# A gated cross-attention and sparse-FFN layer on one core: the order of all five engines' work placed anew, with the same banks and operations

## The chip, the core and the metric

The kernel runs on one core of a Trainium2 chip. A core has a matrix engine (TensorE, PE in the rows), VectorE (DVE), ScalarE (ACT), GpSimd (POOL) and SyncE (SP), which only starts transfers here. Each engine works through its own list in order, and a semaphore holds it back until another engine or a transfer has got far enough. The metric is device time of one execution in microseconds (us), smaller is better; a version is judged by the median of several runs.

## The reference

```python
x = x + tanh(g_xattn) * xattn(layernorm(x), ctx, Wq, Wk, Wv, Wskip)   # x 16x64x512, ctx 16x64x128
x = x + tanh(g_ffn) * ffn(layernorm(x), c1_w, c2_w, w1, w2t)
# xattn, for each of 16 batches: softmax((Wq u)^T (Wk c) / 8) applied to Wv c, plus Wskip u
# ffn, for each of 1024 rows xf: inter = xf @ c1_w.T @ c2_w.T     (rank 16, 1792 wide)
#   in each block of 32 the first largest entry of inter names one of 32 columns of w1 and w2t
#   h = relu(chosen rows of w1 times xf); out = sum of h times the chosen rows of w2t
```

The kernel does the FFN densely: it computes all 1792 products, and a 0/1 mask keeps the first largest of each block.

## The kernel before

Two batches make a tile of 128 rows; the 8 tiles go in 4 pairs. To keep precision with fast matmuls every operand is split in a rounded part and a rest (`_high` on ACT, `_low` on POOL or DVE), and a product takes three matmuls: high by high, high by low, low by high (`three_passes`).

The order in time is written out by hand, five lists of calls of small functions, one list per engine. There is a first stage (tiles 0 and 1 up to the FFN), then the first pair (the FFN of tiles 0 and 1, with the attention of tiles 2, 3 and part of 4 in between), both written call by call, and a loop `for p in range(1, NP)`, whose body does the FFN of pair p and the attention of tiles a = 2p+2 and b = 2p+3 and starts tile a+2.

The steps by name:

- On PE: `G_product`, `A0`, `v0`, `AV(t)` (key and value products), `energy(t)` (12 matmuls of 256 columns), `turn_probs(t, half)` (transposes of the probabilities), `xattn(t)` (9 matmuls of 512 columns), `turn_xf(t)`, `low_rank(t)`, `inter(t, g)` (one group of inter), `HT(p, s)` (w1 by xf, one of 7 steps of a pair, 24 matmuls of 256 columns), `down(p, s)` (12 matmuls of 512 columns). `keep_busy(n)` issues n products of constants whose result nobody reads, 36 in all.
- On ACT: `G_high`, `ctx_high`, `WT_high`, `AV_high`, `exps(t, half)`, `PT_high`, `xfT_high`, `t_high`, `relu(p, s)`, `hT_high(p, s)`, the layernorm of later tiles (`mean`, `centre`, `norm1`, `up_high`), and the high parts of w1, w2, c1, c2 (`w1_high(k)` and so on, 14 chunks k of 128 rows).
- On DVE: `x_stats_step`, `x_up`, `up0_low`, `row_max`, `inv_sums`, `PT_low`, `AV_low(t)`, `x2_step(t)` (first residual and its statistics, the last of which is a one-element operation, L985), `xf_step`, `xfT_low`, `t_low`, `find_max(t, g)` and `scan(t, g)` (together `choose`: block maxima, equality, and the first of each block), `mask(p, s)`, `w1_low(8)` to `w1_low(13)`, `result(t)`.
- On POOL: `x_rstd_step`, `ctx_low`, `up_low`, `normalise(t, half)` (exponentials by their inverse sum), `rstd1_step`, `rstd2_step`, `mean1`, `w1_low(0)` to `w1_low(7)`, `w2_low(k)`, `c1_low`, `c2_low`, `hT_low(p, s)`.
- SP loads x, ctx, w1, w2, c1, c2 in a fixed order, turns the masks with transposing transfers, and stores the result. Its list doesn't change.

What holds PE back: `energy(t)` needs `AV_low(t)`, `up_low(t)` and, from t = 3, `xfT_low(t - 1)`; `turn_probs` needs `normalise`; `xattn` needs both `PT_low`; `HT(p, s)` needs `mask(p, s - 2)`; `down(p, s)` needs `hT_low(p, s)`; `inter(t, 0)` needs `t_low(t)`. The first `HT` stands in PE's list behind `inter(1, 0)`.

Of the kernel before, what the change touches and what calls it, by code (L numbers as in the profile page):

```python
# [1546 lines left out]
```

## Time and profile before

| | us |
|---|---|
| median of 3 timed runs | 241.94 (241.7 to 242.92) |
| the profiled execution | 241.27 |
| its span, from the first to the last instruction | 239.5 |
| PE busy | 226.4 |
| DVE busy | 168.9 |
| ACT busy | 118.3 |
| POOL busy | 116.1 |

The profiled execution is a run of its own, a little below the median. Its span leaves out what lies around the instructions, 1.8 us. Busy times overlap, so they don't add up to the span. PE's matmuls are pipelined and their ends are modelled: in a dense stretch the distance between two starts tells more than a duration. The granted clock is that of TensorE, 1.00 for its full 2.4 GHz and 0.50 for 1.2 GHz.

### The profile page before, as it was taken

The page shows a single profiled execution, that of the slowest core. Times are in us where ns is not written, and L with a number is a line of the kernel's source. Part 1 is how long each engine was busy: PE and PEld are TensorE (multiplying, and loading weights), DVE is VectorE, ACT ScalarE, POOL GpSimd, SP SyncE. Part 2 cuts the span into 40 slices and gives each one's busy share as a digit, 9 for nine tenths or more (in the row PEclk, how much of TensorE's full clock was granted, in tenths as well). Part 3 has the DMA queues.
Part 4 walks back from the last instruction along what each step waited for, and adds up shares of the span by engine and source line. Part 5 has one row for each costly group of instructions (what it writes and reads, how often), then busy time and mean ns, then how long its engine had stood idle before and what let it go on. Part 6 is the DMA issues. An engine that isn't in the chain of part 4 may idle for free.

```text
span 239.5 us, 3995 instructions
## 1 busy us (share of the span) xinstructions
PE 226.4 (95%) x1452; PEld 198.6 (83%) x1452; DVE 168.9 (71%) x298; ACT 118.3 (49%) x336; POOL 116.1 (48%) x137
## 2 busy tenths in 40 slices
...
DMA packets 20931, 17.19 MB, mean 72 GB/s; under 512 B 16176, under 2 KB 16816, under 8 KB 20912
## 3 DMA queue, kind: packets, MB, share of 16 engines
...
q10 hardware_dynamic: 432, 0.26, 0.4%
q14 instruction: 8, 0.07, 0.1%
HBM read 11.17 MB, written 2.10 MB: 55 GB/s over the span
## 4 chain that ended last, share of the span: by engine, by line
PE 84%; DVE 7%; ACT 2%; POOL 2%; DMA 2%; issue 1%; ACTq 0%
PE ffn L336 10%; PE ffn L338 10%; PE ffn L337 10%; PE HT L336 10%; PE HT L337 10%; PE HT L338 10%; PE att L336 3%; PE att L338 3%; PE att L337 3%; PE att L1270 3%; PE in L1323 2%; DMA WT_raw<-in_WvsT 2%; PE in L1307 2%; PE att L1282 1%; PE att L1287 1%
## 5 line engine op out<-in xcount | busy, mean ns | idle before, releaser
L336 PE MATMUL HT<-xfT,w1T_hi 128*128 128x256 f32 x224 | 62.9, 281 | 0.0
L337 PE MATMUL HT<-xfT,w1T_hi 128*128 128x256 f32 x224 | 62.6, 280 | 0.0
L338 PE MATMUL HT<-xfT,w1T_lo 128*128 128x256 f32 x224 | 62.6, 279 | 0.0
L496 POOL TENSOR_TENSOR hT_lo<-h,hT_hi 128x512 fp32r<-128x512 f32 x28 | 36.2, 1294 | 48.1 <-ACT hT_hi L710 48.1
L336 PE MATMUL ffn<-w_hi,hT_hi 128*128 128x512 f32 (+1 forms) x112 | 43.3, 387 | 0.0
L338 PE MATMUL ffn<-w_hi,hT_lo 128*128 128x512 f32 (+1 forms) x112 | 42.6, 380 | 0.0
L336 PEld LDWEIGHTS HT<-xfT,w1T_hi 128*128 128x128 f32 x224 | 42.1, 188 | 0.6 <-DVE h L1041 0.2
L337 PE MATMUL ffn<-w_lo,hT_hi 128*128 128x512 f32 (+1 forms) x112 | 42.5, 380 | 0.0
L337 PEld LDWEIGHTS HT<-xfT,w1T_hi 128*128 128x128 f32 x224 | 42.0, 188 | 0.6
L338 PEld LDWEIGHTS HT<-xfT,w1T_lo 128*128 128x128 f32 x224 | 42.0, 188 | 0.0
L1026 DVE TENSOR_TENSOR_SCAN first<-doubling,in 128x512 bf16<-128x512 bf16 (+1 forms) x32 | 34.7, 1084 | 0.9
L710 ACT ACTIVATE hT_hi<-h 128x512 fp32r<-128x512 f32 x28 | 17.7, 632 | 28.4 <-DVE h L1041 19.5
L1015 DVE TENSOR_REDUCE blk_max<-in 128x16 f32<-128x512 f32 (+1 forms) x32 | 19.7, 616 | 13.1 <-PE in L1323 13.0
L463 POOL TENSOR_TENSOR probs<-probs,inv_sum 128x512 f32<-128x512 f32 x14 | 14.6, 1041 | 27.9 <-DVE inv_sum L966 27.9
L678 ACT ACTIVATE probs<-att,neg_max 128x128 f32<-128x128 f32 x56 | 19.8, 372 | 16.7 <-DVE neg_max L960 16.6
L701 ACT ACTIVATE HT<-HT 128x512 f32<-128x512 f32 x28 | 16.3, 589 | 20.6 <-PE HT L338 20.6
L1041 DVE SCALAR_TENSOR_TENSOR h<-firstT,HT 128x512 f32<-128x512 bf16 x28 | 18.9, 677 | 10.3 <-ACT HT L701 6.3
L338 PEld LDWEIGHTS ffn<-w_hi,hT_lo 128*128 128x128 f32 x112 | 21.0, 188 | 4.3
L337 PEld LDWEIGHTS ffn<-w_lo,hT_hi 128*128 128x128 f32 x112 | 21.1, 188 | 3.7
L336 PEld LDWEIGHTS ffn<-w_hi,hT_hi 128*128 128x128 f32 x112 | 21.1, 188 | 3.5
L1017 DVE TENSOR_TENSOR in<-in,blk_max 128x512 f32<-128x512 f32 (+1 forms) x32 | 20.2, 633 | 1.1
L490 POOL TENSOR_TENSOR w_lo<-w_raw,w_hi 128x512 fp32r<-128x512 f32 x14 | 19.2, 1386 | 1.9 <-ACT w_hi L718 1.9
...
## 6 DMA issues: line engine op xcount, KB each, us to landing
...
w_raw<-in_w SPq DMA_DIRECT2D x7, 512.0 KB, 14.4
...
firstT<-first SPq DMA_TRANSPOSE x32, 2.3
```

Of the source, the lines that this page charges most:

```text
L336: nc.tensor.matmul(ps, lhs_hi, rhs_hi, start=start, stop=False)
L337: nc.tensor.matmul(ps, lhs_hi, rhs_lo, start=False, stop=False)
L338: return nc.tensor.matmul(ps, lhs_lo, rhs_hi, start=False, stop=stop)
L490: nc.gpsimd.tensor_tensor(w2_lo[:, k, :], w2_raw[:, k, :], w2_hi[:, k, :].bitcast(f32), ALU.subtract).then_inc(w2_lo_ready, 1)
L496: nc.gpsimd.tensor_tensor(hT_lo[:, m % 2, :], h[:, m % 2, :], hT_hi[:, m % 2, :].bitcast(f32), ALU.subtract).then_inc(hT_lo_ready, 1)
L678: last = nc.scalar.activation(probs(t)[:, j, b, :], e_ps(t, half)[:, at:at + M], ACT.Exp, bias=neg_max[:, t % 2, col:col + 1], accum_out=r ...
L701: nc.scalar.activation(HT_ps[m % 2][:], HT_ps[m % 2][:], ACT.Relu).then_inc(relu_ready, 1)
L710: nc.scalar.activation(hT_hi[:, m % 2, :], h[:, m % 2, :], ACT.Copy).then_inc(hT_hi_ready, 1)
L1015: nc.vector.tensor_reduce(blk_max[:, 0:w // BLK], blocks, AX.X, ALU.max).then_inc(blk_max_ready, 1)
L1017: nc.vector.tensor_tensor(blocks, blocks, blk_max[:, 0:w // BLK].unsqueeze(2).to_broadcast([P, w // BLK, BLK]), ALU.is_equal).then_inc(is_ ...
L1026: nc.vector.tensor_tensor_scan(first[:, n % FIRSTS, 0:w], doubling[:, 0:w], in_ps[n % 2][:, 0:w], 0.0, ALU.mult, ALU.add).then_inc(first_r ...
L1041: nc.vector.scalar_tensor_tensor(h[:, m % 2, :], flat(firstT[:, 2 * s:2 * s + 2, :]), 1.0, HT_ps[m % 2][:], ALU.is_equal, ALU.mult).then_i ...
```

## The change

The lists of POOL, ACT, DVE and PE are reordered in the first stage, in the first pair and in the loop body; SP's is as it was, as are the functions' operations and the banks. One function changes: `find_max` writes the block maxima alternately to two halves of `blk_max` (with a wait for its own operation two choices earlier), so that a second `find_max` may stand ahead of the `scan` of the first. The number of `keep_busy` products stays 36; three of them go ahead of `G_product`, and four go from before `low_rank(1)` to behind `AV(2)`. Indentation is cut in the diff.

```diff
-blk_max = sb("blk_max", [P, GW // BLK])
+blk_max = sb("blk_max", [P, 2, GW // BLK])
...
 identity()
+zero_t()
+x_rstd_step(0)
 WT_low()
-x_rstd_step(0)
+ctx_low(1)
 x_rstd_step(1)
-ctx_low(1)
 w1_high(2)
 w1_high(3)
 up_low(1)
 w1_low(0)
 normalise(0, 0)
 normalise(0, 1)
+normalise(1, 0)
 w1_low(1)
+normalise(1, 1)
 w1_low(2)
-normalise(1, 0)
-normalise(1, 1)
-w1_low(3)
-zero_t()
+c1_low()
 rstd2_step(0)
-w1_low(4)
-c1_low()
+mean1(2)
 c2_low(0)
 rstd2_step(1)
-mean1(2)
+rstd1_step(2)
 ctx_low(2)
+w1_low(3)
+w1_low(4)
+c2_low(1)
+up_low(2)
 w1_low(5)
+w2_low(0)
 w1_low(6)
-rstd1_step(2)
-c2_low(1)
+w2_low(1)
+c2_low(2)
+w2_low(2)
+mean1(3)
+normalise(2, 0)
 w1_low(7)
-mean1(3)
-up_low(2)
+normalise(2, 1)
+hT_low(0, 0)
+hT_low(0, 1)
+rstd1_step(3)
+w2_low(3)
+w2_low(4)
 ctx_low(3)
-w2_low(0)
-normalise(2, 0)
-w2_low(1)
-normalise(2, 1)
-w2_low(2)
-c2_low(2)
-rstd1_step(3)
-hT_low(0, 0)
-w2_low(3)
 rstd2_step(2)
-hT_low(0, 1)
-w2_low(4)
 w2_low(5)
+c2_low(3)
+up_low(3)
 w2_low(6)
-up_low(3)
 hT_low(0, 2)
+w2_low(7)
 hT_low(0, 3)
 normalise(3, 0)
 normalise(3, 1)
-w2_low(7)
 w2_low(8)
...
     if p < NP - 1:
         normalise(a, 0)
+        normalise(a, 1)
     hT_low(p, 0)
     if p < NP - 1:
-        normalise(a, 1)
+        mean1(b)
+    hT_low(p, 1)
+    if p < NP - 1:
+        rstd1_step(b)
         ctx_low(b)
-        mean1(b)
-        rstd1_step(b)
-    hT_low(p, 1)
-    hT_low(p, 2)
-    if p < NP - 1:
-        rstd2_step(a)
+        up_low(b)
     if a + 2 < TILES:
         mean1(a + 2)
     if p < NP - 1:
-        up_low(b)
+        rstd2_step(a)
+    hT_low(p, 2)
+    if a + 2 < TILES:
+        ctx_low(a + 2)
+    hT_low(p, 3)
+    if p < NP - 1:
+        normalise(b, 0)
+        normalise(b, 1)
     if a + 2 < TILES:
         rstd1_step(a + 2)
-    if p < NP - 1:
-        normalise(b, 0)
...
-WT_high()
+tanh_table()
 G_high()
 ctx_high(0)
+WT_high()
 ctx_high(1)
 A0_high()
+up_high(0)
 w1_high(0)
-up_high(0)
-tanh_table()
+w1_high(1)
 v0_high()
-w1_high(1)
+AV_high(1)
+c1_high()
 up_high(1)
-AV_high(1)
 exps(0, 0)
 exps(0, 1)
 exps(1, 0)
 PT_high(0, 0)
+PT_high(0, 1)
 tanh_gates()
-PT_high(0, 1)
 exps(1, 1)
-ctx_high(2)
-w1_high(4)
-w1_high(5)
 PT_high(1, 0)
 PT_high(1, 1)
+mean(2)
+w1_high(4)
+w2_high(0)
 c2_high(0)
-c1_high()
+ctx_high(2)
+centre(2)
+c2_high(1)
+xfT_high(0)
+xfT_high(1)
+t_high(0)
+w1_high(5)
 w1_high(6)
+norm1(2)
+t_high(1)
+w2_high(1)
+up_high(2)
+c2_high(2)
+w2_high(2)
+AV_high(2)
 w1_high(7)
-mean(2)
-xfT_high(0)
-t_high(0)
-xfT_high(1)
+w1_high(8)
 ctx_high(3)
-c2_high(1)
-t_high(1)
-centre(2)
-norm1(2)
+w2_high(3)
 mean(3)
-AV_high(2)
-up_high(2)
-w2_high(0)
-c2_high(2)
+w2_high(4)
 relu(0, 0)
-w2_high(1)
-w2_high(2)
+w1_high(9)
+relu(0, 1)
 hT_high(0, 0)
 exps(2, 0)
+exps(2, 1)
+hT_high(0, 1)
 centre(3)
-exps(2, 1)
-w1_high(8)
+relu(0, 2)
+w2_high(5)
+w2_high(6)
 PT_high(2, 0)
 PT_high(2, 1)
-relu(0, 1)
-w2_high(3)
-relu(0, 2)
-w1_high(9)
+w2_high(7)
 w1_high(10)
-hT_high(0, 1)
+w1_high(11)
+c2_high(3)
+relu(0, 3)
 AV_high(3)
-relu(0, 3)
...
+AV_high(4)
+norm1(4)
+up_high(4)
 relu(0, 6)
-norm1(4)
-AV_high(4)
-w2_high(12)
 xfT_high(3)
+w2_high(13)
 hT_high(0, 6)
-up_high(4)
-w2_high(13)
 t_high(3)
 exps(4, 0)
+exps(4, 1)
 relu(1, 0)
-exps(4, 1)
 for p in range(1, NP):
...
     hT_high(p, 1)
     if p < NP - 1:
+        PT_high(a, 1)
         centre(b)
         norm1(b)
     if a + 2 < TILES:
         mean(a + 2)
+    if p < NP - 1:
+        up_high(b)
+    relu(p, 2)
+    relu(p, 3)
+    if p < NP - 1:
+        xfT_high(a)
     hT_high(p, 2)
-    relu(p, 3)
-    if p < NP - 1:
-        xfT_high(a)
+    if p < NP - 1:
         AV_high(b)
-        up_high(b)
     if a + 2 < TILES:
         centre(a + 2)
-        norm1(a + 2)
-    if p < NP - 1:
-        exps(b, 0)
-    hT_high(p, 3)
-    if p < NP - 1:
-        exps(b, 1)
+    if p < NP - 1:
         t_high(a)
     relu(p, 4)
-    relu(p, 5)
-    if p < NP - 1:
+    if a + 2 < TILES:
+        ctx_high(a + 2)
+    hT_high(p, 3)
+    if p < NP - 1:
+        exps(b, 0)
+        exps(b, 1)
         PT_high(b, 0)
         PT_high(b, 1)
+    relu(p, 5)
+    if a + 2 < TILES:
+        norm1(a + 2)
+        up_high(a + 2)
     hT_high(p, 4)
-    if a + 2 < TILES:
-        ctx_high(a + 2)
     hT_high(p, 5)
+    if p < NP - 1:
...
     dve.wait_ge(inter_done, n + 1)
+    if n >= 2:
+
+        dve.wait_ge(is_max_ready, n - 1)
     blocks = in_ps[n % 2][:, 0:w].rearrange("p (b i) -> p b i", i=BLK)
-    nc.vector.tensor_reduce(blk_max[:, 0:w // BLK], blocks, AX.X, ALU.max).then_inc(blk_max_ready, 1)
+    maxima = blk_max[:, n % 2, 0:w // BLK]
+    nc.vector.tensor_reduce(maxima, blocks, AX.X, ALU.max).then_inc(blk_max_ready, 1)
     dve.wait_ge(blk_max_ready, n + 1)
-    nc.vector.tensor_tensor(blocks, blocks, blk_max[:, 0:w // BLK].unsqueeze(2).to_broadcast([P, w // BLK, BLK]),
+    nc.vector.tensor_tensor(blocks, blocks, maxima.unsqueeze(2).to_broadcast([P, w // BLK, BLK]),
                             ALU.is_equal).then_inc(is_max_ready, 1)
...
+x_up(1)
 v0_low()
-x_up(1)
 row_max(0, 0)
+AV_low(1)
 row_max(0, 1)
-AV_low(1)
 inv_sums(0, 0)
 row_max(1, 0)
 inv_sums(0, 1)
+inv_sums(1, 0)
 row_max(1, 1)
 PT_low(0, 0)
 PT_low(0, 1)
-inv_sums(1, 0)
 inv_sums(1, 1)
+PT_low(1, 0)
 x2_step(0)
-PT_low(1, 0)
 PT_low(1, 1)
 xf_step(0)
 x2_step(1)
+xf_step(1)
 xfT_low(0)
-xf_step(1)
+xfT_low(1)
 t_low(0)
-xfT_low(1)
 find_max(0, 0)
 t_low(1)
 scan(0, 0)
 mask(0, 0)
 row_max(2, 0)
 row_max(2, 1)
+mask(0, 1)
 inv_sums(2, 0)
 choose(0, 1)
 inv_sums(2, 1)
+choose(1, 1)
 PT_low(2, 0)
 PT_low(2, 1)
-mask(0, 1)
+w1_low(8)
+find_max(0, 2)
 x2_step(2)
-choose(1, 1)
+mask(0, 2)
+scan(0, 2)
+mask(0, 3)
 xf_step(2)
-w1_low(8)
 w1_low(9)
-mask(0, 2)
-mask(0, 3)
+w1_low(10)
 AV_low(3)
 xfT_low(2)
-find_max(0, 2)
-scan(0, 2)
+find_max(1, 2)
+scan(1, 2)
 row_max(3, 0)
 row_max(3, 1)
-w1_low(10)
 w1_low(11)
 w1_low(12)
+t_low(2)
 inv_sums(3, 0)
-find_max(1, 2)
 inv_sums(3, 1)
-scan(1, 2)
-t_low(2)
-w1_low(13)
+mask(0, 4)
+choose(0, 3)
+find_max(1, 3)
 PT_low(3, 0)
-mask(0, 4)
...
 t_low(3)
-find_max(2, 0)
-scan(2, 0)
 find_max(3, 0)
-scan(3, 0)
 row_max(4, 0)
+row_max(4, 1)
 result(0)
 result(1)
-row_max(4, 1)
+scan(3, 0)
 for p in range(1, NP):
     a, b = 2 * p + 2, 2 * p + 3
-    mask(p, 0)
     if p < NP - 1:
...
+    mask(p, 0)
     choose(2 * p, 1)
     mask(p, 1)
-    choose(2 * p + 1, 1)
     if p < NP - 1:
         PT_low(a, 0)
         PT_low(a, 1)
+    choose(2 * p + 1, 1)
+    if p < NP - 1:
+        x2_step(a)
+    mask(p, 2)
+    if p < NP - 1:
+        xf_step(a)
     find_max(2 * p, 2)
     scan(2 * p, 2)
-    mask(p, 2)
-    if p < NP - 1:
-        x2_step(a)
-        xf_step(a)
-    find_max(2 * p + 1, 2)
-    mask(p, 3)
     if p < NP - 1:
         xfT_low(a)
         AV_low(b)
...
-        row_max(b, 1)
         inv_sums(b, 0)
         inv_sums(b, 1)
-        t_low(a)
+        PT_low(b, 0)
+    choose(2 * p, 3)
     mask(p, 4)
-    if p < NP - 1:
-        PT_low(b, 0)
+    mask(p, 5)
+    if p < NP - 1:
         PT_low(b, 1)
-    choose(2 * p, 3)
-    mask(p, 5)
     find_max(2 * p + 1, 3)
+    if p < NP - 1:
+        find_max(a, 0)
+        x2_step(b)
     scan(2 * p + 1, 3)
     if p < NP - 1:
-        x2_step(b)
         xf_step(b)
-        find_max(a, 0)
         xfT_low(b)
     mask(p, 6)
     if p < NP - 1:
...
+keep_busy(3)
 G_product()
-keep_busy(3)
+keep_busy(2)
 A0()
 v0()
 AV(1)
 energy(0)
-keep_busy(2)
+keep_busy(4)
 energy(1)
-keep_busy(4)
+keep_busy(5)
 turn_probs(0, 0)
 turn_probs(0, 1)
-keep_busy(5)
+turn_probs(1, 0)
 xattn(0)
-turn_probs(1, 0)
 turn_probs(1, 1)
+xattn(1)
 keep_busy(4)
-xattn(1)
 turn_xf(0)
 keep_busy(4)
 keep_busy(4)
+turn_xf(1)
 low_rank(0)
-turn_xf(1)
+inter(0, 0)
+low_rank(1)
 AV(2)
-inter(0, 0)
 keep_busy(4)
-low_rank(1)
 inter(1, 0)
 HT(0, 0)
 HT(0, 1)
 energy(2)
 inter(0, 1)
 HT(0, 2)
+turn_probs(2, 0)
 inter(1, 1)
-turn_probs(2, 0)
+HT(0, 3)
 turn_probs(2, 1)
+inter(0, 2)
+inter(1, 2)
 xattn(2)
-inter(0, 2)
-HT(0, 3)
+down(0, 0)
 AV(3)
-down(0, 0)
 down(0, 1)
 turn_xf(2)
 HT(0, 4)
 energy(3)
 low_rank(2)
-inter(1, 2)
 down(0, 2)
 HT(0, 5)
+inter(0, 3)
+inter(1, 3)
 turn_probs(3, 0)
 turn_probs(3, 1)
 down(0, 3)
...
 HT(1, 1)
 for p in range(1, NP):
     a, b = 2 * p + 2, 2 * p + 3
+    if p < NP - 1:
+        turn_probs(a, 0)
     inter(2 * p, 1)
     inter(2 * p + 1, 1)
     HT(p, 2)
     if p < NP - 1:
-        turn_probs(a, 0)
-    inter(2 * p, 2)
-    if p < NP - 1:
         turn_probs(a, 1)
     down(p, 0)
-    inter(2 * p + 1, 2)
     if p < NP - 1:
         xattn(a)
+    inter(2 * p, 2)
     HT(p, 3)
     down(p, 1)
...
         low_rank(a)
+    inter(2 * p + 1, 2)
+    if p < NP - 1:
         energy(b)
+    down(p, 2)
     HT(p, 5)
-    down(p, 2)
-    inter(2 * p, 3)
     if p < NP - 1:
         turn_probs(b, 0)
         turn_probs(b, 1)
+    inter(2 * p, 3)
     down(p, 3)
-    if p < NP - 1:
+    inter(2 * p + 1, 3)
+    if p < NP - 1:
+        inter(a, 0)
         xattn(b)
-    inter(2 * p + 1, 3)
-    if p < NP - 1:
-        inter(a, 0)
     HT(p, 6)
     down(p, 4)
     if p < NP - 1:
         turn_xf(b)
     down(p, 5)
+    if a + 2 < TILES:
+        AV(a + 2)
     if p < NP - 1:
         low_rank(b)
         HT(p + 1, 0)
         inter(b, 0)
     if a + 2 < TILES:
-        AV(a + 2)
+        energy(a + 2)
     down(p, 6)
-    if a + 2 < TILES:
-        energy(a + 2)
     if p < NP - 1:
         HT(p + 1, 1)
```

## Rows read from the trace of the kernel before

**Rows 1.** The page, part 1: busy us, share of the span, instructions.

```profile
PE 226.4 (95%) x1452; PEld 198.6 (83%) x1452; DVE 168.9 (71%) x298; ACT 118.3 (49%) x336; POOL 116.1 (48%) x137
```

**Rows 2.** Busy times by stage: stage, length, PE, PEld, DVE, ACT, POOL, granted clock, DMA.

```profile
0.00:34.00 34.00, 26.78 (x130) 17.73 (x131) 21.34 (x48) 21.62 (x71) 25.29 (x39) 0.95 0.85 330
34.00:66.00 32.00, 28.96 (x202) 26.18 (x202) 26.93 (x45) 22.54 (x59) 25.99 (x27) 1.00 0.08 17
66.00:236.00 170.00, 169.93 (x1118) 154.17 (x1117) 119.59 (x205) 74.13 (x208) 64.83 (x71) 1.00 0.13 29
```

**Rows 3.** The waits of PE: who waited for whom, us, times, longest.

```profile
PE att L1270 <- POOL probs L463: 2.0, 1, 2.0
...
PE att L336 <- DVE v_parts L955: 0.5, 1, 0.5
...
PE att L336 <- issue: 0.5, 1, 0.5
```

**Rows 4.** Timeline of PE: start, us, line, operation, tiles [idle time before, releaser].

```profile
1.65 2.74 PE L1227 MATMUL HT<-doubling 128*128 128x512 bf16 x6 [1.65 <-DVE doubling L918]
4.87 0.80 PE L1373 MATMUL HT<-Wkq_raw 128*128 128x128 f32 x2 [0.48 <-DMA Wkq_raw<-in_Wkq]
...
9.10 0.34 PE L336 MATMUL in<-ctx_parts,G_hi 128*128 128x128 f32 x1 [1.42 <-POOL ctx_parts L444]
...
34.06 0.28 PE L336 MATMUL HT<-xfT,w1T_hi 128*128 128x256 f32 x1
...
39.60 0.28 PE L338 MATMUL HT<-xfT,w1T_lo 128*128 128x256 f32 x1
...
83.76 0.44 PE L1323 MATMUL in<-c2T,t_parts 128*128 128x512 f32 x1
84.28 0.66 PE L1293 MATMUL att<-ident,xf 128*128 128x128 f32 x4
```

**Rows 5.** Timeline of POOL.

```profile
17.53 2.52 POOL L475 TENSOR_TENSOR w1T_lo<-w_raw,w1T_hi 128x512 fp32r<-128x512 f32 x2
20.00 2.05 POOL L463 TENSOR_TENSOR h<-h,inv_sum 128x512 f32<-128x512 f32 x2
...
56.84 3.40 POOL L490 TENSOR_TENSOR w_lo<-w_raw,w_hi 128x512 fp32r<-128x512 f32 x2 [1.19 <-ACT w_hi L718]
```

**Rows 6.** Timeline of DVE.

```profile
23.41 1.28 DVE L971 TENSOR_TENSOR hT_lo<-ffn,hT_hi 128x512 fp32r<-128x512 f32 x2
...
26.54 0.75 DVE L978 SCALAR_TENSOR_TENSOR rows<-ffn,tanh_g,rows 128x512 f32<-128x512 f32 x1 [0.74 <-PE ffn L1287]
...
38.44 0.59 DVE L935 TENSOR_TENSOR A_parts<-att,A_parts 64x128 fp32r<-64x128 f32 x2 [0.94 <-ACT v_parts L664]
...
39.98 0.29 DVE L955 TENSOR_TENSOR v_parts<-att,v_parts 128x128 fp32r<-128x128 f32 x1
...
52.54 1.22 DVE L985 TENSOR_TENSOR var<-mv,eps 128x1 f32<-128x1 f32 x1
...
66.31 1.88 DVE L1007 TENSOR_TENSOR w1T_lo<-w_raw,w1T_hi 128x512 fp32r<-128x512 f32 x3
...
71.43 1.44 DVE L1007 TENSOR_TENSOR w1T_lo<-w_raw,w1T_hi 128x512 fp32r<-128x512 f32 x1
```

**Rows 7.** Busy times of two short stretches, columns as in rows 2.

```profile
9.20:12.50 3.30, 3.30 (x16) 3.27 (x17) 2.23 (x4) 2.21 (x7) 2.25 (x3) 0.51 1.04 427
12.70:16.20 3.50, 2.36 (x17) 1.78 (x17) 2.10 (x7) 2.91 (x16) 2.60 (x3) 1.00 1.03 412
```

**Rows 8.** Groups by line, of POOL and of ACT: busy us, mean ns | idle before.

```profile
L496 POOL TENSOR_TENSOR hT_lo<-h,hT_hi 128x512 fp32r<-128x512 f32 x28 | 36.2, 1294 | 48.1 <-ACT hT_hi L710 48.1
...
L739 ACT ACT_TABLE_LOAD x1 | 1.3, 1283 | 2.1 <-issue 2.1
```

**Rows 9.** The transfers issued at L375, the seven loads of w2.

```profile
L375 SPq DMA_DIRECT2D w_raw<-in_w x7: 432/628/1469, 8.9 to 13.4; - x7
...
DMA to landing us min/median/max: 12.3/14.4/16.4
```

More of the change, by code:

```diff
@@ L558, in _ @@
             normalise(3, 1)
-            w2_low(7)
             w2_low(8)
-            c2_low(3)
+            w2_low(9)
+            hT_low(0, 4)
+            w2_low(10)
+            mean1(4)
+            w2_low(11)
             ctx_low(4)
-            hT_low(0, 4)
-            mean1(4)
-            w2_low(9)
+            w2_low(12)
             rstd1_step(4)
-            w2_low(10)
-            w2_low(11)
+            rstd2_step(3)
             hT_low(0, 5)
-            rstd2_step(3)
             up_low(4)
-            w2_low(12)
             w2_low(13)
@@ L805, in _ @@
             PT_high(2, 0)
             PT_high(2, 1)
-            relu(0, 1)
-            w2_high(3)
-            relu(0, 2)
-            w1_high(9)
+            w2_high(7)
             w1_high(10)
-            hT_high(0, 1)
+            w1_high(11)
+            c2_high(3)
+            relu(0, 3)
             AV_high(3)
-            relu(0, 3)
+            hT_high(0, 2)
+            w2_high(8)
+            w2_high(9)
             norm1(3)
-            w2_high(4)
-            w1_high(11)
+            w1_high(12)
@@ L818, in _ @@
             up_high(3)
-            w2_high(5)
-            hT_high(0, 2)
-            w2_high(6)
-            w1_high(12)
             xfT_high(2)
+            ctx_high(4)
             hT_high(0, 3)
+            t_high(2)
             exps(3, 0)
-            t_high(2)
-            c2_high(3)
             exps(3, 1)
             relu(0, 4)
-            w2_high(7)
             w1_high(13)
-            ctx_high(4)
-            w2_high(8)
+            hT_high(0, 4)
+            w2_high(10)
+            relu(0, 5)
@@ L834, in _ @@
             PT_high(3, 0)
-            w2_high(9)
             PT_high(3, 1)
-            w2_high(10)
-            hT_high(0, 4)
-            relu(0, 5)
+            w2_high(11)
+            w2_high(12)
+            hT_high(0, 5)
             mean(4)
-            w2_high(11)
             centre(4)
-            hT_high(0, 5)
+            AV_high(4)
+            norm1(4)
+            up_high(4)
             relu(0, 6)
-            norm1(4)
-            AV_high(4)
-            w2_high(12)
             xfT_high(3)
+            w2_high(13)
@@ L849, in _ @@
             hT_high(0, 6)
[L850 to L851 removed]
             t_high(3)
             exps(4, 0)
+            exps(4, 1)
             relu(1, 0)
[L855 removed]
             for p in range(1, NP):
                 a, b = 2 * p + 2, 2 * p + 3
+                if p < NP - 1:
+                    mean(b)
                 hT_high(p, 0)
@@ L861, in _ @@
                 if p < NP - 1:
-                    mean(b)
                     PT_high(a, 0)
-                    PT_high(a, 1)
-                relu(p, 2)
-                if p < NP - 1:
                     ctx_high(b)
@@ L873, in _ @@
                     mean(a + 2)
-                hT_high(p, 2)
+                if p < NP - 1:
+                    up_high(b)
+                relu(p, 2)
                 relu(p, 3)
@@ L908, in _ @@
                 if p < NP - 1:
+                    t_high(b)
                     relu(p + 1, 0)
@@ L1184, in _ @@
                     AV_low(b)
+                mask(p, 3)
+                if p < NP - 1:
                     row_max(b, 0)
+                    t_low(a)
+                    row_max(b, 1)
+                find_max(2 * p + 1, 2)
                 scan(2 * p + 1, 2)
                 if p < NP - 1:
-                    row_max(b, 1)
                     inv_sums(b, 0)
                     inv_sums(b, 1)
-                    t_low(a)
+                    PT_low(b, 0)
+                choose(2 * p, 3)
                 mask(p, 4)
+                mask(p, 5)
                 if p < NP - 1:
-                    PT_low(b, 0)
                     PT_low(b, 1)
-                choose(2 * p, 3)
-                mask(p, 5)
                 find_max(2 * p + 1, 3)
+                if p < NP - 1:
+                    find_max(a, 0)
+                    x2_step(b)
                 scan(2 * p + 1, 3)
                 if p < NP - 1:
-                    x2_step(b)
                     xf_step(b)
-                    find_max(a, 0)
                     xfT_low(b)
@@ L1207, in _ @@
                     scan(a, 0)
-                    t_low(b)
-                    find_max(b, 0)
                 if a + 2 < TILES:
@@ L1212, in _ @@
                 if p < NP - 1:
+                    t_low(b)
+                    find_max(b, 0)
                     scan(b, 0)
@@ L1436, in _ @@
             down(0, 3)
-            inter(0, 3)
+            xattn(3)
             HT(0, 6)
-            inter(1, 3)
-            xattn(3)
+            inter(2, 0)
+            AV(4)
             down(0, 4)
-            AV(4)
-            inter(2, 0)
             turn_xf(3)
@@ L1446, in _ @@
             low_rank(3)
+            energy(4)
+            inter(3, 0)
+            down(0, 6)
             HT(1, 0)
-            inter(3, 0)
-            energy(4)
-            down(0, 6)
             HT(1, 1)
```

26 lines of the change are left out of this document (11 added, 15 removed).

## Prediction, made before the changed kernel ran

> **What bounds the kernel now.** I read the page's list of busy times first: PE 226.4 us of 239.5, DVE 168.9, the others about half [rows 1]. Then the busy times by stage, because a mean hides where PE still waits: of the 34 us until the first HT product PE is busy 26.78 (and part of that is the 36 `keep_busy` products), in the first pair of tiles, 34 to 66, it misses 3.04, and from 66 to 236 only 0.07 [rows 2]. So the loop has nothing to give; it can only lose. What an order can win lies in the first stage, whose end is the start of HT(0,0) at 34.06, and in the 3.04 us of the first pair, which PE's list of waits names: 2.0 for normalised probabilities, 0.5 for `AV_low(2)`, 0.5 that ends with `up_low(3)` [rows 3]. PE's useful work after 34.06 is the same on both sides, so
>
> time after = time before + (shift of the first HT product) + (change of PE's waits after it).
>
> Matmuls of 256 columns start every 0.118 us (48 from 34.06 to 39.60, first and last row), so one HT step is 2.83 us, and a 512-column one takes twice that: `down`, twelve of them, 2.8, `xattn`, nine, 2.1 [rows 4].
>
> **First stage.** Before, tile 1 sets the end. `xattn(1)` waits for `PT_low(1, .)`, which comes at 23.41 on DVE, behind `x2_step(0)`; and tile 1's probabilities are normalised only at 20.00 to 22.05, as POOL first does `w1_low(1)` and `(2)`, 17.53 to 20.05 [rows 5, 6]. From 26.5, the end of `xattn(1)` (DVE goes on at 26.54), to HT(0,0) it is 7.5 us of x2, statistics, rstd, xf, two turns and `low_rank` [rows 4, 6].
>
> After, with the same durations:
> - G. Nine instead of six `keep_busy` stand ahead of `G_product`; three of them cost 0.43 each at the low clock of the start, from 1.65 [rows 4], so G comes at 5.5 (1.65 and nine times 0.43) instead of 4.87, +0.6. What is queued behind it: `G_low` on DVE, then `ctx0_low`, `x_stats_step(1)`, `x_up(0)`, `up0_low`, for which energy(0) waits. `up_high(0)`, now ahead of `w1_high(0)`, gives 0.5 of it back. energy(0) starts at 10.4 as before, between 10.2 and 10.8.
> - `ctx_low(1)` no longer stands behind `x_rstd_step(1)`, so AV(1) leaves the path at 8.1 (9.10 before, when PE stood idle for it [rows 4]). Then came 3.3 us at a granted clock of 0.51, practically the 1.2 GHz level, through AV(1) and energy(0); after 12.7 it is 1.00 [rows 7]. PE will again stand idle ahead of energy(0), about 1.6 us; I cannot tell whether the clock falls. It matters little: POOL is the next bound. `up_low(1)` ends at 13.2 and `w1_low(0)`, 1.26 like the others [rows 5], at 14.5.
> - Then `normalise(0, 0)`, `(0, 1)`, `(1, 0)` in a row, 1.0 each (two took 2.05 [rows 5]): 15.5, 16.5, 17.5. PE turns them, `xattn(0)` runs 18.1 to 20.5. ACT's exponentials of tile 1's second half follow its `PT_high(0, 1)` and end at 19.3; `normalise(1, 1)` ends at 20.5 instead of 22.05. `PT_high(1, 1)` copies until 21.9, `PT_low(1, 1)` on DVE, behind `x2_step(0)`, ends at 23.4, and `xattn(1)` ends at 24.0 instead of 26.5: -2.5.
> - From there the tail gets longer by 0.6: inter(0, 0) now stands ahead of `low_rank(1)`, which waits with it for `t_low(0)`; and `t_high(1)` stands behind two `w1_high` and `norm1(2)` on ACT, 1.8 us. The four `keep_busy` moved behind AV(2) hide in that wait. HT(0,0) at 26.5 - 2.5 + 7.5 + 0.6 = 32.1: **-1.95**. Bounds: -2.5 if the tail stays 7.5, -0.9 if G's 0.6 and 0.5 of a low clock come through whole.
>
> `w2_high(0)` is moved on ACT from behind `up_high(2)` to about 23, ahead of `xfT_high(0)`; its transfer, issued at 8.9 and 12.3 to 16.4 us on the way [rows 9], is there at 21.2 if the first is the quickest, so I cost it at nothing; at 25.3 it would cost 2.2. The Tanh as ACT's first function costs nothing: one table load of 1283 ns serves all functions of the run [rows 8], and it stays under the wait for G.
>
> **First pair.** DVE and POOL are the narrow engines here. Following the new orders from 32.1: HT(0,0), HT(0,1) and energy(2) start without a wait, since `AV_low(2)` ends at 37.3, before HT(0,1) does (the 0.5 of [rows 3] goes). turn_probs(2, 0) is put off by one HT step, but `normalise(2, 0)` now has three more POOL operations of 1.3 ahead of it and ends at 42.5: PE waits 0.35. turn_probs(2, 1) is put behind HT(0,3), which hides `normalise(2, 1)` at 45: the 2.0 goes. xattn(2) waits 0.25 for `PT_low(2, 0)`, which stands behind `choose(1, 1)`. energy(3) is where the wait comes back: DVE does `mask(0, 3)`, `xf_step(2)`, `w1_low(9)`, `w1_low(10)`, `AV_low(3)` (1.85, from 38.44 to 40.27 for tile 2 [rows 6]), `xfT_low(2)` until 60.6, PE is there at 58.9: 1.7. turn_probs(3, 1) waits 0.35 for POOL. Sum 2.65. The before had 3.0 named, and 0.7 more in handovers and in ends that the page models longer than the start pitch [rows 2 to 4]: 3.75 - 2.65 = **-1.1**. Bounds: -2.6 if DVE is 1.5 quicker (`w1_low` 0.6 each when POOL is quiet, 1.2 to 1.4 when not [rows 6]), +0.9 if it is 2 slower.
>
> Here a rule speaks against the change. A DVE operation on one element took 1.22 us at 52.54, as long as the POOL subtractions of that time; six `w1_low` took 0.63 to 1.44 [rows 6]. The Trainium skill, SBUF — State Buffer, on the shared port pair of VectorE and GpSimd, says that the pair is an exclusive lock held for a whole instruction, and the loser stands still. By that rule each of the three `w1_low` now ahead of `AV_low(3)` waits out a POOL subtraction, and the term would be near 0 instead of -1.1 (by rows, the second rival below). The rows bear the rule out where both engines are busy; my 1.25 for each `w1_low` has that in it already.
>
> **Loop.** turn_xf(3) starts at 84.28, 0.3 after the 512-column product ahead of it has run its 0.24 from 83.76 [rows 4]; after, `xf_step(3)` ends at 80 and PE is there at 81: **-0.3**. In the loop's new order the cover is thin in a few places: energy(b) needs `AV_high(b)` on ACT (an estimate: three pieces of DVE's 0.29 [rows 6], behind `xfT_high(a)` and `hT_high(p, 2)`) and `AV_low(b)` on DVE (1.85), some 3.95 in all from turn_xf(a), under AV(b), HT(p, 4), `low_rank(a)` and one inter, also 3.95; `hT_low(p, 4)` (1.29 [rows 8]) follows `up_high(a + 2)`, which waits for xattn(b): 2.75 under HT(p, 6)'s 2.83; turn_probs(a, 0), now first in the body, has 0.2 over its POOL operation. I take 0.15 at two places: **+0.3**, with bounds of 0 and +1.5 (0.25 at three places in two bodies). The operand of `find_max` that gets a second buffer only lifts a wait of DVE on itself; I cost it at nothing, as DVE waits for its own operation before it anyway.
>
> **Sum.** -1.95 - 1.1 - 0.3 + 0.3 = -3.05. The profiled run took 241.27 (span 239.5 and 1.8 around it), so 238.2 there; the median of the timed runs is 0.67 above it, 241.94, so 238.9.
>
> **Rivals.**
> - *The clock falls once more.* After `low_rank(0)` PE stands nearly idle for 1.3 us, where four `keep_busy` stood before. A stretch like that of [rows 7] on HT work costs half of its 3.3 us, 1.7: 240.6. For it: the fall came after 1.42 us of idling [rows 4]. Against: from 34 on all waits, up to 2.0, left the clock at 1.00 [rows 2, 3].
> - *The pair takes it back.* DVE is late by 2 at energy(3), since its `w1_low` and one-element operations take their longest [rows 6] or `choose(1, 1)` is late: 241.94 - 1.95 + 0.9 = 240.9, no change that can be measured. For it: the pair's last wait is thin already. Against: three `w1_low` in 1.88 where POOL was quiet.
> - *POOL becomes the bound, slower.* From `rstd2_step(1)` at 26.5 POOL has twelve operations without a pause until `normalise(2, 0)`; I put them at 1.29. Where DVE was busy beside it two took 3.40 [rows 5], 1.7 each. Ten at 1.7 make it 4.4 later, and turn_probs(2, 0), then inter(1, 1), `choose(1, 1)`, `PT_low(2, 0)` and xattn(2) stand behind it: 238.9 + 4.4 = 243.3. It decides from a mean of 1.7 on. Against: the mean of `hT_low` is 1.29 [rows 8].
>
> **Chances.** Forecast 0.60 (its own range 237.4 to 240.4), clock 0.14, pair 0.15, POOL 0.11. About 0.5%, 1.2 us, is what a measurement of this kernel can tell from no change: faster below 240.7, slower above 243.2. The forecast, most of the clock's case and a little of the pair's are faster: 0.72; same 0.17; slower 0.11. Range 237.4 to 242.2: above it lies POOL's case, below it the best bounds of stage and pair together.
>
> **What would show it.** HT(0,0) at 32.1 (31.5 to 33.2) and `xattn(1)`'s end at 24.0; PE's list of waits without the 2.0 at turn_probs(2, 1), with 1 to 2 us at energy(3) for DVE; `normalise(2, 0)` ending near 42.5; PE without gaps from 70 to 232. Wrong if HT(0,0) comes after 33.2, if POOL's line to `normalise(2, 0)` takes over 18 us, or if PE's waits after 66 pass 1 us.

## The result, and the profile after

The changed kernel takes 236.05 us (median of 4 timed runs, 234.75 to 236.3) against 241.82 for the kernel before on the same chip: ratio 0.9743, 95% interval 0.9701 to 0.9784, 5.8 us faster. That is below the range on record. The profiled execution took 234.75 us with a span of 232.9, the fastest of its runs: its mean granted clock was 1.000; in its four other runs it was 0.993, as in the profile before, and they took 235.6 to 236.3.

Part 1 of the page, the busy times by stage and the whole list of PE's waits of the changed kernel, as in [rows 1 to 3]:

```profile
PE 223.3 (96%) x1452; PEld 196.4 (84%) x1452; DVE 167.0 (72%) x298; ACT 118.0 (51%) x336; POOL 114.6 (49%) x137
```

```profile
0.00:34.00 34.00, 27.45 (x150) 18.12 (x151) 22.49 (x50) 25.59 (x80) 26.08 (x43) 1.00 0.87 330
34.00:66.00 32.00, 31.61 (x221) 28.99 (x220) 28.78 (x53) 25.05 (x75) 27.44 (x28) 1.00 0.13 26
```

```profile
PE HT L1235 <- DVE doubling L917: 1.6, 1, 1.6
PE att L336 <- DVE up_parts L1071: 1.1, 1, 1.1
PE in L1331 <- DVE t_parts L1001: 1.0, 1, 1.0
PE ffn L336 <- POOL xfT L456: 1.0, 1, 1.0
PE ffn L1278 <- POOL h L463: 0.7, 1, 0.7
PE att L336 <- DVE ctx_parts L1062: 0.5, 1, 0.5
PE att L1278 <- POOL probs L463: 0.4, 1, 0.4
PE in L336 <- POOL WT L448: 0.2, 1, 0.2
PE ffn L1301 <- DVE xf L990: 0.2, 1, 0.2
```

From 34 to 66 PE misses 0.39 us where it missed 3.04 [rows 2]; the 2.0 of [rows 3] is gone, 0.4 stays (turn_probs(2,0)), and no wait of energy(3) is in the list at all. All the others lie ahead of HT(0,0). Its timeline of PE, lines that answer to [rows 4]: G, energy(0), the first HT product, and the end of HT(0,4) with energy(3) right behind it.

```profile
4.91 0.38 PE L1381 MATMUL HT<-Wkq_raw 128*128 128x128 f32 x2
...
9.34 0.35 PE L336 MATMUL att<-A_parts,up_parts 128*128 128x256 f32 x1 [1.07 <-DVE up_parts L1071]
...
31.84 0.28 PE L336 MATMUL HT<-xfT,w1T_hi 128*128 128x256 f32 x1
...
58.01 0.28 PE L338 MATMUL HT<-xfT,w1T_lo 128*128 128x256 f32 x1
58.13 0.36 PE L336 MATMUL att<-A_parts,up_parts 128*128 128x256 f32 x1
```

HT(0,0) starts 2.22 us earlier (34.06 to 31.84); PE's last product ends 6.54 earlier (236.77 to 230.23). So 4.3 us came behind the first HT product, where 1.1 were forecast. Summed over PE's timeline, each start less the start pitch of the product before it, the gaps from HT(0,0) to HT(1,2) fall from 3.88 to 0.48 us. Such sums move by some 0.5 us with the pitch one takes. A measure without a pitch: from HT(0,0) to HT(1,2) PE takes 64.56 us before and 60.67 in e4_no_loop below, which issues the same products in between.

### The profile page after: what moved, and what is told of

Same layout as the page of the kernel before. It is cut to its first block, busy times and chain, and to the rows that moved or that the text cites. A ratio compares the mean times of both kernels' runs of the same rounds, so it can differ in the third digit from the quotient of the medians.

```text
span 232.9 us, 4025 instructions
## 1 busy us (share of the span) xinstructions
PE 223.3 (96%) x1452; PEld 196.4 (84%) x1452; DVE 167.0 (72%) x298; ACT 118.0 (51%) x336; POOL 114.6 (49%) x137
## 4 chain that ended last, share of the span: by engine, by line
PE 86%; POOL 6%; ACT 4%; DVE 3%; issue 1%
PE ffn L336 11%; PE ffn L338 11%; PE ffn L337 11%; PE HT L336 10%; PE HT L338 10%; PE HT L337 10%; PE att L336 3%; PE in L1331 3%; PE att L338 2%; PE att L337 2%; PE att L1278 2%; POOL w_lo L490 2%; PE in L1315 2%; PE HT L1235 1%; PE att L1295 1%; PE att L1290 1%
## 5 line engine op out<-in xcount | busy, mean ns | idle before, releaser
L700 ACT ACTIVATE HT<-HT 128x512 f32<-128x512 f32 x28 | 16.4, 585 | 24.9 <-PE HT L338 24.8
L490 POOL TENSOR_TENSOR w_lo<-w_raw,w_hi 128x512 fp32r<-128x512 f32 x14 | 18.3, 1310 | 0.8 <-ACT w_hi L717 0.8
```

The lines of the kernel that those rows point to most:

```text
L490: nc.gpsimd.tensor_tensor(w2_lo[:, k, :], w2_raw[:, k, :], w2_hi[:, k, :].bitcast(f32), ALU.subtract).then_inc(w2_lo_ready, 1)
L700: nc.scalar.activation(HT_ps[m % 2][:], HT_ps[m % 2][:], ACT.Relu).then_inc(relu_ready, 1)
```

## The experiments

The kernels ran in four groups, each beside runs of the kernel before on its own chip; ratios are to those. The granted clock of a run moves the time too, so I also compare means of the runs at a clock of 0.991 to 0.994: the kernel before 241.44 (27 runs), the changed kernel 236.03 (7 runs). The clock depends in part on the order itself, so such a pair of means is a help and not a proof.

**The four first cuts.** The lists were cut behind tile 1's first small products and joined from the old and the new order; all carry the new `find_max`. The pair alone, cut at the same names (e2_pair), has no time: its lists wait for each other in a circle. The 2.0 us that the first expectation puts at energy(3) is that of turn_probs(2,1).

```diff
 # e1_stage: new order up to here, then the old; POOL's cut, ACT's list
 rstd2_step(1)        # POOL: behind it w1_low(3), w1_low(4), ctx_low(2), w1_low(5), w1_low(6), rstd1_step(2)
 norm1(2)             # ACT: waits for rstd1_step(2) ...
 t_high(1)            # ... and inter(1,0) for this
 # e3_loop: first stage and pair old, loop new; e4_no_loop: the reverse
```

> All four engines follow the new order up to the end of tile 1's first small products (PE's inter(1,0)) and then the old order; the loop is the old one. Theory A (the stage is worth its 2.2 us of the first HT, and what comes after is a separate gain of the pair's order): first HT at about 32, time 1.5 to 2.2 us under the kernel before, 239.6 to 240.3 us, with TensorE's waits in the first pair still near 3 us, among them the 2.0 us one at energy(3). Rival B (the pair's waits vanish only because the stage is done earlier): the waits behind the first HT fall under 1 us here too and the time is near 236.5 us. Rival C (the two must be changed together): the time stays within 1 us of the kernel before.

> The old first stage and first pair, the new loop. Theory A: the loop had 0.3 us of TensorE's waits to give, so 241.3 to 241.9 us. Rival D (part of the unexplained gain is the loop's): 1 us or more under the kernel before.

> The new first stage and first pair, the old loop. Theory A: 0 to 0.4 us above the changed kernel, 236.0 to 236.5 us. Rival D: 1 us or more above it, 237 us or later, with TensorE's waits in the loop that the changed kernel does not have.

e3_loop: 242.36 against 242.67, 0.9993 (0.9957 to 1.0029). e4_no_loop: 234.9, 0.971 (0.9668 to 0.9751), and at a clock of 1.000 234.76 (4 runs) where the changed kernel has 234.75 and 235.18. No gain of the loop's new order can be seen either way. e1_stage: 1.0051 (1.0019 to 1.0082), at 0.993 243.6 (2 runs), a cut that went wrong and says why: `norm1(2)` on ACT stood ahead of `t_high(1)` while POOL's `rstd1_step(2)`, which it waits for, came only at 35.4, behind four `w1_low` and a `ctx_low` of the old list. ACT's and PE's timelines of it, in a run with a mean clock of 0.965:

```profile
36.02 0.72 ACT L640 ACTIVATE up<-centred,rstd 128x512 f32<-128x512 f32 x1 [3.14 <-POOL rstd L440]
```

```profile
37.70 0.80 PE L1327 MATMUL in<-c2T,t_parts 128*128 128x512 f32 x1 [3.28 <-DVE t_parts L1002]
```

The lists hang together across engines; a stage can't be cut at one name. None of the three theories is decided by this run.

**The two halves, cut so that they fit, and the whole.**

```diff
 # e1b_stage: as e1_stage, POOL's cut moved
 rstd2_step(1)
+rstd1_step(2)        # still new order; from here the old one
 # e2b_pair: old order up to tile 1's inter(1,0) (POOL: up to ctx_low(2)), then the new pair, old loop
```

> The first stage alone once more, with POOL's list cut behind rstd1_step(2), so that ACT's norm1(2) no longer holds up t_high(1): HT(0,0) is to start at 31.8 to 32.3 as in the changed kernel; from there every engine follows the old order, and the loop is the old one. Theory A (stage and pair are separate gains): 2 us under the kernel before at the same clock, with TensorE's waits behind HT(0,0) still 3 to 4 us, the largest the 2.0 for normalise(2,1). Rival B (the pair's waits go because the stage is early): those waits under 1 us, 4 us or more under the kernel before. Rival C (coupled): no gain, the pair's waits grow by what the stage gives.

> The pair alone: the old order up to TensorE's inter(1,0) (POOL up to ctx_low(2)), then the new order to the end of the first pair, the old loop. Theory A: HT(0,0) at 34 as before, TensorE's gaps behind it under 1.2 us instead of 3.9, 2.5 to 3.9 us under the kernel before at the same clock. Rival B: within 1 us of the kernel before, gaps behind HT(0,0) near 3 us. Rival E (what the prediction had: DVE late at energy(3)): a wait of 1 to 2 us at energy(3), 1 to 2 us under the kernel before.

> The changed kernel itself, beside the two halves on the same chip. Theory A: the gains of the two halves add up to its own within 1 us. Rival C: its gain is 2 us or more above their sum. Theory F (the clock is part of the gain): its runs have a granted clock of 0.993 to 1.000, those of the kernel before 0.97 to 0.99, and the difference of the medians is 1 us or more above the 6.5 us that the two profiled runs of before and after differ by; without F it is 5.5 to 6.5 us.

e1b_stage 238.66 against 242.01, 0.9866 (0.9834 to 0.9897); e2b_pair 240.73, 0.9956 (0.9928 to 0.9985); the changed kernel again 236.11, 0.9769 (0.9732 to 0.9805). At 0.991 to 0.994: 238.64 (4 runs), 240.67 (2 runs). So the stage alone is worth 2.8, the pair alone 0.8, both 5.4: 1.8 us belong to neither (1.3 by the medians of this group). That lies between theory A's 1 and rival C's 2; the times alone don't decide, the waits do. Theory F's gain of 7.5 or more isn't there either: it is 5.9 by the medians and 5.4 at equal clock, so some 0.5 goes with the clock.

With the stage alone HT(0,0) starts at 32.51 (31.8 to 32.3 expected) and the 2.0 at turn_probs(2,1) stays; rival B falls. PE's gaps behind HT(0,0) sum to 4.0 there, much of it no wait but products at a granted clock of 0.81 and 0.76, from 44 to 52 us. With the pair alone they sum to 4.2, with two waits in other places; theory A fails, and so does rival E, as energy(3) doesn't wait. PE's wait with the stage alone:

```profile
PE att L1274 <- POOL probs L463: 2.0, 1, 2.0
```

PE's waits of the pair alone, at energy(2) and turn_probs(2,0), and on ACT what `AV_high(2)` (L660) stands behind:

```profile
PE att L336 <- DVE v_parts L955: 2.5, 1, 2.5
...
PE att L1274 <- POOL probs L463: 1.5, 1, 1.5
```

```profile
34.20 0.71 ACT L629 ACTIVATE centred<-centred,neg_mean 128x512 f32<-128x512 f32 x1
...
36.87 0.72 ACT L640 ACTIVATE up<-centred,rstd 128x512 f32<-128x512 f32 x1 [1.20 <-POOL rstd L440]
...
39.70 0.56 ACT L660 ACTIVATE A_parts<-att 64x128 fp32r<-64x128 f32 x2
```

The same three lines in the changed kernel:

```profile
23.83 0.71 ACT L628 ACTIVATE centred<-centred,neg_mean 128x512 f32<-128x512 f32 x1
...
29.79 0.71 ACT L639 ACTIVATE up<-centred,rstd 128x512 f32<-128x512 f32 x1
...
33.31 0.55 ACT L659 ACTIVATE A_parts<-att 64x128 fp32r<-64x128 f32 x2
```

There tile 2's statistics lie between 23.8 and 30.5, under tile 1's turns, 7 to 10 us earlier, while HT(0,0) is only 2.5 earlier.

A part of each half's gain lies in no wait. Behind HT(1,2) the 512-column products of `down` start 235.1 ns apart on average in the traces of the kernel before and of e6_before_fill, and 232.3 to 232.5 in those of all fifteen others, also where the loop is the old one. With the old loop that makes 0.65 us in all. As both halves have it, the 1.8 that belong to neither are rather too few. What the fifteen share is the new `find_max`; no run has it alone, so the cause isn't shown.

**Where the coupling lies.** First only the named wait was lifted:

```diff
 # e7_pair_av, from e2b_pair, ACT
 t_high(1)
+AV_high(2)
 ...
 w2_high(2)
-AV_high(2)
```

> The pair alone (old first stage, new pair, old loop) with one more edit: on ACT AV_high(2) goes from behind w2_high(2) to directly behind t_high(1). Theory H (the new pair needs tile 2's statistics on ACT and POOL to have been done under the first stage; on the old stage norm1(2) and what stands behind it keep AV_high(2) until 39.7, and energy(2) waits 2.5 us for it): energy(2)'s wait falls to 0.5 us or less, the wait for normalise(2,0) behind it shrinks too, 1.5 to 2.7 us under the pair alone, 238.0 to 239.2 us. Rival I (POOL and DVE are late by as much anyway, so the wait moves to turn_probs(2,0) or xattn(2)): within 0.8 us of the pair alone.

241.43 against 242.79, 0.9965 (0.9931 to 1.0): nothing gained on the pair alone. energy(2)'s wait went to 0.9, but 1.2 came up at HT(0,2) and 2.4 at turn_probs(2,0): rival I. Then whole lists were exchanged by engine.

```diff
 # e12_pool_act: POOL and ACT new throughout; VectorE and TensorE old up to inter(1,0), new behind
 # e13_pe_dve: VectorE and TensorE new throughout; POOL and ACT old up to there, new behind
```

> By engine instead of by stage: POOL and ACT follow the new order throughout, VectorE and TensorE the old order up to the end of the first stage and the new one from there; old loop. Theory H' (the new pair needs tile 2's statistics, centre(2), rstd1_step(2), norm1(2) and up_high(2), to lie under the first stage, and these lie on ACT and POOL): energy(2) waits 0.5 us or less and TensorE's gaps behind HT(0,0) are under 2 us against 4.2 with the pair alone, 237.3 to 239 us. Rival M (all four lists of the stage are needed): gaps of 3 us or more behind HT(0,0), 240 us or later.

> The complement: TensorE and VectorE follow the new order throughout, POOL and ACT the old order up to the end of the first stage and the new one from there; old loop. Theory H': the pair still waits for tile 2's late statistics, gaps behind HT(0,0) of 3 us or more, HT(0,0) between 32.5 and 34.5, 239.5 us or later. Rival N (the orders of VectorE and TensorE carry the stage and the pair, POOL's and ACT's hardly matter): 238 us or earlier.

e12_pool_act 237.52 against 241.64, 0.9833 (0.9777 to 0.9889); at 0.993 237.5, 3.9 of the 5.4 us. HT(0,0) stays at 33.98, the gaps behind it are 0.75. e13_pe_dve 247.18, 1.0198 (1.0151 to 1.0245). HT(0,0) comes at 41.35 there, far behind the 32.5 to 34.5 expected, since PE and DVE now ask for tile 1 in an order in which POOL and ACT don't deliver it: PE waits 2.7 at turn_probs(1,0) while POOL does `w1_low(1)` and `(2)`. Behind HT(0,0) it waits again at energy(2). From PE's lists of waits, first e12_pool_act (0.2 of it behind HT(0,0)), then e13_pe_dve (all of it behind):

```profile
PE att L1274 <- POOL probs L463: 0.5, 2, 0.3
```

```profile
PE att L336 <- DVE v_parts L955: 2.3, 1, 2.3
```

So the lists of POOL and ACT in the first stage are what makes the new pair nearly free of waits; VectorE's and TensorE's orders of the stage add the other 1.5. That it is tile 2's statistics in those two lists, as H' says, fits where they stand (24.9 and 31.5 in e12_pool_act) but isn't shown, as no run moves them alone.

**Single terms of the pair**, each one edit on the changed kernel.

```diff
 # e8_turn_back, PE
 inter(1, 1)
+turn_probs(2, 1)
 HT(0, 3)
-turn_probs(2, 1)
 # e9_dve_late, VectorE
 w1_low(10)
+w1_low(11)
+w1_low(12)
 AV_low(3)
 ...
 row_max(3, 1)
-w1_low(11)
-w1_low(12)
 # e15_norm, POOL
+normalise(2, 0)
 w2_low(2)
 mean1(3)
-normalise(2, 0)
```

> The changed kernel with turn_probs(2,1) put back ahead of HT(0,3) on TensorE, nothing else. Theory A' (TensorE's own move is what takes away the 2.0 us for normalise(2,1)): a wait of 1.2 to 1.7 us there, since normalise(2,1) ends at 44.6 and TensorE is there at 43.1; 1.2 to 1.7 us above the changed kernel at the same clock, 237.3 to 237.8 us. Rival J (the move matters little, as TensorE would only wait at a later place instead): within 0.5 us of the changed kernel.

> The changed kernel with VectorE's w1_low(11) and w1_low(12) moved from behind row_max(3,1) to ahead of AV_low(3), so that AV_low(3) ends 1.3 us later at 0.65 each and 2.5 us later at 1.25 each. Theory K (energy(3) does not wait in the changed kernel only by 0.05 to 0.7 us of slack, as w1_low(9) and (10) took 0.65 each with POOL idle beside them): TensorE waits 0.7 to 1.9 us at energy(3) and the time is 0.7 to 1.9 us above the changed kernel, 236.8 to 238.0 us. Rival L (there is slack of 2 us or more): no wait at energy(3), 236.1 us.

> The changed kernel with normalise(2,0) on POOL moved ahead of w2_low(2) and mean1(3). Theory A (the last term of TensorE's waits in the pair that is right as predicted, 0.2 to 0.4 us at turn_probs(2,0), stands behind POOL's w2_low(2)): that wait is 0.1 us or less, 0.2 to 0.5 us under the changed kernel at the same clock. Rival S (POOL is then late by as much at normalise(2,1) or hT_low(0,0)): no difference.

e8_turn_back 237.44, 0.979 (0.9744 to 0.9836); at 0.992 to 0.993 237.50 (4 runs), 1.5 above the changed kernel; PE waits 1.5 at turn_probs(2,1). The move behind HT(0,3) is what hides `normalise(2,1)`. e9_dve_late 236.2, 0.9734 (0.9685 to 0.9783); at 0.993 236.67 (3 runs), 0.6 above. Its timeline of DVE, and PE behind it:

```profile
55.47 2.49 DVE L1006 TENSOR_TENSOR w1T_lo<-w_raw,w1T_hi 128x512 fp32r<-128x512 f32 x4
```

```profile
60.44 0.36 PE L336 MATMUL att<-A_parts,up_parts 128*128 128x256 f32 x1 [0.98 <-DVE xfT L995]
```

Four `w1_low` at 0.62 each, and 1.25 us more work make energy(3) wait 0.98: the slack was 0.3 at most, so K holds for the wait; the time came out a little under its 0.7 to 1.9. e15_norm 236.63, 0.979 (0.9744 to 0.9836); at a clock of 0.999 236.16 (3 runs), 1.2 above the changed kernel's two runs at 1.000 (234.75, 235.18): the wait at turn_probs(2,0) goes, and 0.4 at HT(0,3) for `w1_low(7)` and 0.4 at xattn(2) for `PT_low(2,0)` come. The term is where it was put, but lifting it costs more elsewhere. Theory A's gain isn't there; rival S had the right reason, but neither the two places nor the 1.2.

**The clock.** The change moves more of the constant products than the two groups named above it: two also go from behind energy(0) to behind `G_product`, four from behind energy(1) to behind energy(0), five from behind turn_probs(0,1) to behind energy(1). None goes into the gap ahead of energy(0).

```diff
 # e6_before_fill, PE of the kernel before
+keep_busy(4)
 AV(1)
+keep_busy(2)
 energy(0)
-keep_busy(2)
+keep_busy(6)
 # e14_fill4, PE of the changed kernel (e10_after_fill: also four ahead of energy(1), three ahead of turn_probs(1,0))
 AV(1)
+keep_busy(4)
 energy(0)
```

> The kernel before with ten more keep_busy products where TensorE stood idle in the first stage (four ahead of AV(1), two behind it, four more behind energy(0)); no order changes. Theory F (part of the change's gain is that TensorE idles less in the first stage, so that the granted clock stays at its upper level): the clock from 9 to 20 us is 1.00, HT(0,0) comes at 32.5 to 33.5, the median is 1 to 2.5 us under the kernel before and its runs spread less. Rival G (DVE, ACT and POOL set the stage's end, whatever the clock): HT(0,0) stays at 34 and the time within 0.5 us of the kernel before, or up to 1 us above it where the fillers come in the way.

> The changed kernel with eleven more keep_busy products where TensorE still idles in the first stage: four ahead of energy(0), four more ahead of energy(1), three ahead of turn_probs(1,0). Theory F' (in the changed kernel the stage is the only place left where the clock falls, and each run of low clock there costs about 1.3 us): nearly all runs at a clock of 1.000, HT(0,0) at 31.8 to 32.1, median 234.7 to 235.2 us. Rival G' (the fillers do not keep the clock, or come in the way): median 235.8 us or later, clocks of 0.984 to 0.993 as without them.

> The changed kernel with four more keep_busy products ahead of energy(0) and no others. With eleven more, one transfer of instructions landed at 195.2 us among the transposes that HT(3,1) waits for, 1.3 us nearer to them than in the changed kernel, and HT(3,1) waited 1.7 us. Theory Q (each added product brings that transfer forward by its own share of TensorE's instruction stream, and four do not bring it onto the transposes): no wait at HT(3,1), the clock at 1.000 in most runs, 234.7 to 235.5 us. Rival R (the wait at HT(3,1) has another cause that any added product sets off): 1.5 us or more of wait there, 236.3 us or later.

e6_before_fill 242.0, 1.0002 (0.9976 to 1.0028): the clock stays at 1.00 until 44 us, HT(0,0) comes at 33.34, as theory F had it, but the 0.7 is lost again further back, in a low stretch from 47 to 51 and a wait of 1.6 in the loop (last section), and the median is the same. e10_after_fill 237.04, 0.9768 (0.9724 to 0.9812): F' holds for its clock, but not for HT(0,0), at 32.59, nor for its time, for the same wait; e14_fill4 235.56, 0.9721 (0.9678 to 0.9763), with a clock of 1.000 in all six of its runs, 234.8 to 235.6. Busy times of PE from 8 to 16 us, columns PE, granted clock, DMA share, GB/s: the changed kernel run a second time, then e14_fill4.

```profile
8.00:12.00 4.00, 2.58 (x16) 0.69 1.03 418
12.00:16.00 4.00, 4.00 (x17) 0.50 1.04 407
```

```profile
8.00:12.00 4.00, 3.52 (x26) 1.00 1.04 423
12.00:16.00 4.00, 3.23 (x20) 1.00 1.03 400
```

In the changed kernel's second profile PE idles 1.42 us ahead of energy(0), the clock falls to the 1.2 GHz level (0.50), and HT(0,0) comes at 34.39 instead of 31.84. With four products in that gap the 2.4 GHz level stays, and HT(0,0) comes at 32.59. Of the 2.55 us between the changed kernel's two profiles some 0.75 goes with G, not with this stretch: G starts at 5.46 in the second, not at 4.91, as it does in e14_fill4:

```profile
5.46 0.63 PE L1381 MATMUL HT<-Wkq_raw 128*128 128x128 f32 x2
...
32.59 0.28 PE L336 MATMUL HT<-xfT,w1T_hi 128*128 128x256 f32 x1
```

e14_fill4's median is under the changed kernel's, but the intervals overlap (e4_no_loop's, 234.9, is lower still); that it is better is not shown.

## Why the prediction was too high

The direction was right, the size not: 238.9 forecast, 236.05 measured. The step that failed is the term of the first pair, -1.1, and in it the wait of 1.7 us at energy(3), which didn't come because VectorE's operations ahead of it ran at their lower price.

- **First pair, -1.1: measured -3.4 by the gaps, -3.9 by the end points.** The prediction kept 2.65 us of waits: turn_probs(2,0) 0.35, xattn(2) 0.25, energy(3) 1.7, turn_probs(3,1) 0.35. Measured are 0.4, 0, 0, 0. `normalise(2,0)` ends at 42.27 (42.5 forecast), so POOL's part was read rightly. DVE's was not: `xfT_low(2)` was to end at 60.6 and ends at 57.98. DVE and POOL of the changed kernel just ahead of it:

```profile
47.77 0.68 DVE L1006 TENSOR_TENSOR w1T_lo<-w_raw,w1T_hi 128x512 fp32r<-128x512 f32 x1
...
51.41 0.16 DVE L984 TENSOR_TENSOR var<-mv,eps 128x1 f32<-128x1 f32 x1
...
54.37 1.29 DVE L1006 TENSOR_TENSOR w1T_lo<-w_raw,w1T_hi 128x512 fp32r<-128x512 f32 x2
...
57.30 0.68 DVE L995 TENSOR_TENSOR xfT<-att,xfT 128x512 fp32r<-128x512 f32 x1
```

```profile
47.58 0.55 POOL L440 TENSOR_TENSOR rstd<-var_eps,minus_half 128x1 f32<-128x1 f32 x1
...
53.42 0.73 POOL L486 TENSOR_TENSOR c2T<-c_raw,c2T 32x256 fp32r<-32x256 f32 x1
56.38 1.31 POOL L456 TENSOR_TENSOR up_parts<-up,up_parts 128x512 fp32r<-128x512 f32 x1 [2.24 <-ACT up_parts L648]
```

  The two `w1_low` at 54.37 take 0.65 each and the third 0.68, where 1.25 was put for each: 1.8 us. The one-element operation takes 0.16 where one of before took 1.22 [rows 6]: 1.1; and HT(0,0) is 0.3 earlier than forecast. The prediction doesn't say what it put for the one-element operation: with 1.22 these differences come to 3.1, without it to 2.0, against the 2.6 found, so the prices carry it but the split stays open. POOL stands idle from 54.1 to 56.4, waiting for `up_high(3)` on ACT. The prediction priced DVE's operations as if POOL were busy beside them, without following POOL's list to that moment; that list was in the diff. The rule cited from the Trainium skill, SBUF — State Buffer, section "SBUF: two separate sides" (a shared port pair, held for a whole instruction), agrees with the rows at 51.41 and 54.37: POOL is idle beside them, so there is nobody to wait for. It does not with the `w1_low` at 47.77, which is as quick beside a POOL operation of one element, as far as the rough spans of POOL can tell. The lower bound in the text, -2.6 with DVE 1.5 quicker, had the right price, though the pair came out below it.

  The rest of the 4.3 behind HT(0,0) is no wait: behind HT(1,2) e4_no_loop takes 137.49 us where the kernel before takes 138.15, with the same order and nearly no gaps in either, through the closer starts of `down` told of above. The prediction has no term for that.
- **First stage, -1.95: measured -2.22, in part by luck.** `xattn(1)` ends at 23.4 (24.0 forecast); the tail took 8.4 (8.1). G came at 4.91, not 5.5: the first of the nine products start 0.43 apart, the last 0.22. In seven of the ten traces with the whole new stage all nine start 0.43 apart and G comes at 5.46, as forecast. At full clock HT(0,0) then starts at 32.5 to 32.6 (e1b_stage, e10_after_fill, e14_fill4), a term of -1.5; with one low stretch, as the trace before has it, at 33.0 and 33.3 (e9_dve_late, e8_turn_back), a term of -0.8 to -1.1. "It matters little" of the clock was wrong: at 0.993 the changed kernel takes 236.0, at 1.000 234.75 and 235.18, 1.1 us less, and against e14_fill4, with G at the same time, the low stretch of the profile with 34.39 moved the end of the stage by 1.8.
- **Loop, 0: right as a sum** (e3_loop, e4_no_loop). Its -0.3 at turn_xf(3) came, but in the pair's list and so in the 3.4 above; its +0.3 of thin cover did not come: behind HT(1,2) the page has no wait of PE.
- **The rivals.** POOL as the bound: refuted, its line from `rstd2_step(1)` at 25.58 to the end of `normalise(2,0)` took 16.7 us, under the 18 set as a sign, its subtractions of 512 columns 1.26 to 1.31 each (ten of them at 1.7 would have made it 4.1 later, not 4.4). The pair takes it back: refuted, though the slack at energy(3) is 0.3 us at most (e9_dve_late). The clock: it does fall in most runs, in the first stage and not behind `low_rank(0)`.
- What the prediction didn't say at all is that stage and pair are not two summands: of 5.4 us some 1.8 come only with both, through the lists of POOL and ACT (e12_pool_act).
